# A post-layernorm transformer layer on one core: four places where an instruction or a load stands elsewhere

## The chip, the core and the metric

The kernel runs on one core of a Trainium2 chip (trn2). A core has TensorE (matmul, PE in the profile, its weight loads PEld), VectorE (DVE), ScalarE (ACT), GpSimd (POOL) and SyncE (SP), which here only issues DMAs. Time is the device time of one launch in microseconds, lower is better.

## The reference

```
x  = L0_attn_x                                   # (2, 2048, 256)
qkv = einsum('bsd,dhf->bshf', x, w_qkv) + b_qkv  # 16 heads, q, k, v of 64 each
q = q*cos + rotate_half(q)*sin;  k = k*cos + rotate_half(k)*sin
scores = q @ k.T / sqrt(192) + alibi(head);  causal mask;  weights = softmax(scores)
x = layernorm(x + (weights @ v) @ w_out + b_out)
h = silu((x @ w1.T)*w1_s) * ((x @ w2.T)*w2_s)    # 256 -> 1024
h = gelu((h @ h1.T)*h1_s);  h = gelu((h @ h2.T)*h2_s)      # 1024 -> 1024, twice
x = layernorm(x + (h @ w3.T)*w3_s)               # 1024 -> 256
```

All is float32. The kernel gets its accuracy from splits: a tensor is cast to fp32r (high part), the rest is the low part, and a product is made of two or three matmuls.

## The kernel before

Three blocks follow one another, each with its own program for every engine; a block begins when all engines have ended the one before.

**Projection** (`project`). Eight chunks of 512 tokens (two batch rows, four chunks each). A chunk is a row of units on TensorE: per unit two groups of six matmuls for queries or keys, and, two units late, one group for values, each group in the next of eight PSUM banks. VectorE multiplies each query or key group by rotation tables (L455) and adds the bias of the values (L468); GpSimd subtracts and adds the products (L358, L360), and SyncE and ScalarE store the result, half each (`store_qk`, L249). ScalarE waits for GpSimd before each of its stores, so what stands behind a store in its program waits too. The rotation tables of a chunk are made in the first four chunks: SyncE loads rows of cosine and sine (`load_tables`, L270), ScalarE repeats them four times (`repeat`, L390 and L392, tile `reps`), TensorE turns them (L510), as groups 4 and 5 of the chunk before their own, VectorE copies them out (L483), ScalarE scales them (L399). x is split by ScalarE (L374) and GpSimd (L328).

**Attention** (`attention`). 16 pairs of heads, eight steps each, so 128 steps. A step handles two tiles of 128 queries, a long one (9 to 16 key tiles, growing over the steps) and a short one (8 to 1, shrinking), together always 17. Its work flows over three iterations of the loop. TensorE makes the scores (L968), five units of up to 512 keys for each of two heads, VectorE adds a distance bias and takes the row minimum in one instruction (L888), ScalarE exponentiates and sums (L819), TensorE turns the weights by 128x128 transposes (L979), ScalarE and VectorE copy them out of PSUM (L828, L918), TensorE multiplies by v (L1012). The division by the sum comes last: VectorE takes the reciprocals of the 128x4 sums (L897) and copies each 64 times (L901, tile `inv_rows`), TensorE turns this (L989), ScalarE copies the turned tile out (L838, tile `inv_wide`), and VectorE multiplies (L910, tile `o_turned`). Each step is done in two rounds on every engine. Scores, turned weights and turned reciprocals go through a ring of seven PSUM banks in one fixed order, the list ENTRIES; an entry waits for the copy that frees the bank seven entries back. `by_act` says which engine copies an entry. Order within each engine is written out by hand; nothing is planned at run time. Meanwhile GpSimd prepares the bias and the splits of the next pair (L749, L774, L781) and splits pieces of the feed-forward's weights (L792, L794). SyncE stores each step's output (`store`, L686) and, near the end, loads the feed-forward's first operands into the buffers that attention leaves: `load_next(0)` and, after the last scores, `load_next(1)`, which is 2 MB of attention output and four weight slabs of 512 KB (L691, L697). The block ends for SyncE when these loads and the last stores have landed (L740).

**Feed-forward** (`feed_forward`). Four chunks of 1024 tokens. A chunk begins with the output projection: ScalarE casts attention's output in pieces (`attn_high`, L1251, tile `hb_hi`), VectorE takes the low parts (L1326), four pieces for each half of 512 tokens, and TensorE multiplies (L1449, L1452, L1454), per tile of 128 tokens eight k-steps of three matmuls. Two k-steps use one piece. Then follow layernorm, the gated layer, two layers of 1024x1024 (L1477, L1478) and the last one. Weights that are exact in fp32r need no low part; the kernel tests this at run time.

## Time and profile before

| | |
|---|---|
| runs | 2605.16, 2608.5, 2609.96 us, median 2608.5 |
| profiled execution | 2606.21 us, its span 2604.4 us |
| busy TensorE | 2528.3 us, 97% |
| busy VectorE | 1725.7 us, 66% |
| busy ScalarE | 1368.4 us, 53% |
| busy GpSimd | 699.0 us, 27% |
| DMA | 298.4 MB, mean 115 GB/s |

Projection runs to about 300 us of the span, attention to about 1835, the feed-forward to the end. Times below are microseconds from the span's start. A row of a timeline gives the start and the time of an instruction, or of several alike (x4), and in brackets how long its engine stood idle before it and what ended that. A busy share near 1 does not say that an engine never waits: 3% of this span are 76 us.

### The profile page before, as it was taken

The numbers are of one execution on the slowest core, as the hardware profiler recorded it, in microseconds if no ns is written. First come the engines' busy times: TensorE is split into PE (matmuls) and PEld (weight loads), VectorE is DVE, ScalarE is ACT, GpSimd is POOL, SyncE is SP. The second block draws the span as 40 slices with busy tenths as digits, with TensorE's granted clock in tenths as the row PEclk, the third lists the DMA queues.
The fourth block names the chain that finished last, engine by engine and source line by source line (L and its number), as shares of the span: only waits on it lengthen the run. The fifth ranks groups of instructions, "written<-read, shape, count | busy, mean of one in ns | idle before, by whom it ended". The sixth has DMA issues, their size and how long they took to land. (4 is left out here: it accounts for less than half of the span.)

```text
span 2604.4 us, 57172 instructions
## 1 busy us (share of the span) xinstructions
PE 2528.3 (97%) x22246; PEld 2155.7 (83%) x22246; DVE 1725.7 (66%) x4485; ACT 1368.4 (53%) x2451; POOL 699.0 (27%) x488
## 2 busy tenths in 40 slices
PE   7999799999999999999999999999799999999998
PEld 5788688888888888888888888888688888888887
DVE  7888777777777777777877777777531722723613
ACT  2100266666666666666666666666343444434432
POOL 5666634224314414404413422400110000010000
PEclk9999999999999999999999999999899999999999
DMA  5667612212202212211221221221443544445434
GB/s 175 200 207 232 216 32 86 89 34 88 86 32 90 85 42 80 86 68 62 76 73 58 89 86 34 88 103 34 136 170 144 203 158 175 169 160 199 143 145 147
DMA packets 145281, 298.40 MB, mean 115 GB/s; under 512 B 22132, under 2 KB 65268, under 8 KB 137080
## 3 DMA queue, kind: packets, MB, share of 16 engines
q1 hardware_dynamic: 132440, 277.14, 30.7%
q10 hardware_dynamic: 12576, 17.58, 2.4%
q8 instruction: 185, 3.03, 0.5%
q14 instruction: 80, 0.66, 0.1%
HBM read 198.17 MB, written 96.47 MB: 113 GB/s over the span
## 5 line engine op out<-in xcount | busy, mean ns | idle before, releaser
L828 ACT ACTIVATE long_pt<-ps_ring 128x512 f32<-128x512 f32 (+1 forms) x448 | 243.1, 574 | 457.0 <-PE ps_ring L979 456.1
L888 DVE CUSTOM_DVE_ANT_0 long_rows<-ps_ring,bias,row_min 128x512 f32<-128x512 f32 (+2 forms) x640 | 398.3, 667 | 84.4 <-PE ps_ring L968 84.4
L979 PE MATMUL ps_ring<-ident,long_rows 128*128 128x128 f32 x3200 | 413.3, 278 | 6.4 <-ACT long_rows L819 6.1
L819 ACT ACTIVATE long_rows<-long_rows,row_min 128x1152 f32<-128x1152 f32 (+7 forms) x256 | 415.6, 1636 | 3.1 <-DVE row_min L888 3.1
L1012 PE MATMUL ps_v<-long_pt,v 128*64 128x128 f32 x6400 | 405.7, 277 | 0.0
L1012 PEld LDWEIGHTS ps_v<-long_pt,v 128*64 128x64 f32 x6400 | 344.1, 137 | 72.1 <-issue 63.3
L979 PEld LDWEIGHTS ps_ring<-ident,long_rows 128*128 128x128 f32 x3200 | 344.1, 140 | 59.2 <-issue 56.8
L918 DVE COPY long_pt<-ps_ring 128x512 f32<-128x512 f32 (+1 forms) x448 | 258.0, 600 | 86.4 <-PE ps_ring L979 83.6
L792 POOL CAST piece_hi<-piece 128x512 fp32r<-128x512 f32 x48 | 30.4, 633 | 943.1 <-DVE lo_max L924 485.9
L968 PE MATMUL ps_ring<-high 64*128 64x512 f32 (+2 forms) x1280 | 260.0, 401 | 18.0 <-DVE low L871 11.8
L888 DVE CUSTOM_DVE_ANT_0 long_rows<-ps_ring,bias 128x512 f32<-128x512 f32 x256 | 166.7, 689 | 144.7 <-PE ps_ring L968 144.7
L1301 ACT ACTIVATE hid<-ps_m,s_hid 128x512 f32<-128x512 f32 x128 | 88.3, 690 | 284.0 <-PE ps_m L1478 284.0
L968 PE MATMUL ps_ring<-low,high 64*128 64x512 f32 (+2 forms) x1280 | 233.4, 359 | 0.0
L968 PE MATMUL ps_ring<-high,low 64*128 64x512 f32 (+2 forms) x1280 | 233.3, 359 | 0.0
L455 DVE SCALAR_TENSOR_TENSOR prods<-ps_p,b_qk,tables 128x512 f32<-128x512 f32 x256 | 175.1, 745 | 38.4 <-PE ps_p L529 29.4
L1477 PE MATMUL ps_m<-ha_hi,high 128*128 128x512 f32 x512 | 199.5, 390 | 0.0
L1478 PE MATMUL ps_m<-ha_lo,high 128*128 128x512 f32 x512 | 199.2, 389 | 0.0
L1477 PE MATMUL ps_m<-hb_hi,high 128*128 128x512 f32 x512 | 199.2, 389 | 0.0
L1478 PE MATMUL ps_m<-low,high 128*128 128x512 f32 x512 | 199.2, 389 | 0.0
L819 ACT ACTIVATE short_rows<-short_rows,row_min 128x1024 f32<-128x1024 f32 (+7 forms) x256 | 196.1, 775 | 0.0
L749 POOL TENSOR_SCALAR bias<-rel,slopes 128x1024 f32<-128x1024 f16 (+2 forms) x64 | 176.3, 2764 | 66.1 <-DMA low<-qk_scratch 54.0
L968 PEld LDWEIGHTS ps_ring<-high 64*128 64x128 f32 x1280 | 121.7, 185 | 73.2 <-issue 48.8
(128 smaller groups left out, 4832.2 us busy)
## 6 DMA issues: line engine op xcount, KB each, us to landing
high<-slab_scratch SPq DMA_DIRECT2D x200, 512.0 KB, 4.4
low<-qk_scratch SPq DMA_DIRECT2D x32, 1024.0 KB, 7.3
qk_scratch<-turned_qk SPq DMA_DIRECT2D x256, 64.0 KB, 2.1
qk_scratch<-turned_qk ACTq DMA_DIRECT2D x256, 64.0 KB, 2.3
v_scratch<-v_rows SPq DMA_DIRECT2D x16, 1024.0 KB, 4.4
v<-v_scratch SPq DMA_DIRECT2D x16, 1024.0 KB, 6.3
attn_scratch<-o_turned SPq DMA_DIRECT2D x256, 64.0 KB, 1.6
piece<-in_slabs SPq DMA_DIRECT2D x48, 256.0 KB, 3.8
```

What stands on the lines that cost most here:

```text
L455: op = dve.scalar_tensor_tensor(prods[:, u % 2, 2 * half + f, :], ps[:, n % 8, :], b_qk[:, x, half, g:g + 1], tables[:, x, (f + half) % 2, ...
L749: return pool.tensor_scalar(bias[:, n % 2, head, at], rel[:, at], slopes[:, 2 * n + head:2 * n + head + 1], None, ALU.mult)
L819: act.activation(r, r, ACT.Exp, bias=row_min[:, t, head, last:last + 1], scale=-1.0, accum_out=row_sum[:, kind, head:head + 1]).then_inc(e ...
L828: act.activation(pt[kind][:, head, k0:k0 + k, :], ps[:, bank(e), 0:k * P].rearrange("p (k c) -> p k c", k=k), ACT.Copy).then_inc(out_by_ac ...
L888: dve.tensor_tensor_reduce(rows_of(step, kind)[:, head, k0:k0 + w], ps[:, bank(("s", unit, head)), 0:w], bias[:, of_pair(step) % 2, head, ...
L918: dve.tensor_copy(pt[kind][:, head, k0:k0 + k, :], ps[:, bank(e), 0:k * P].rearrange("p (k c) -> p k c", k=k)).then_inc(out_by_dve, 1)
L968: last = pe.matmul(ps[:, bank(("s", unit, head)), 0:max(2 * P, w)], a[part, m, q], b[part, m, keys], start=i == 0, stop=i == 2)
L979: last = pe.transpose(ps[:, bank(e), j * P:(j + 1) * P], rows_of(step, kind)[:, head, (k0 + j) * P:(k0 + j + 1) * P], ident[:])
L1012: last = pe.matmul(ps_v[d, kind, :], v[:, n % 2, k, d], pt[kind][:, head, k, :], start=k == 0, stop=k == t)
L1301: act.activation(hid[:, n % 2, :], ps_m[:, n % 4, :], ACT.Gelu, scale=s_hid[:, 2 + layer, m:m + 1]).then_inc(gelu_ready, 1)
L1477: pe.matmul(out, wh, hi[:, k, half_cols(half)], start=k == 0, stop=False)
L1478: last = pe.matmul(out, wh, lo[:, k, half_cols(half)], start=False, stop=k == tiles - 1 and not lo_weights)
```

## The change

Five edits.

1. Projection: the tables' rows of chunk 1 are loaded between the weight loads, and those of chunk c+2 in chunk c at unit 4, where those of chunk c+1 were loaded in chunk c at unit 1. ScalarE repeats the rows of chunk c+1 before the first unit's store of chunk c, not before the fourth's. The tiles `x_raw`, `x_hi`, `x_lo` are allocated first.
2. Attention: the 64-fold copy of the reciprocals goes to ScalarE, after its first copy of round 1; the copy of the turned tile out of PSUM goes to VectorE, at the end of its round.
3. Attention, last step: SyncE issues `load_next(1)` before the stores of step 126.
4. Feed-forward: ScalarE's first table load (L1245) stands behind the eight casts of `attn_high`.
5. Feed-forward: TensorE's first tile of each half waits for each of the four pieces when it comes to it, where it waited for two at once.

```diff
@@ by_act
     if e[0] == "i":
-        return True
+        return False
@@ project, sync
             load_w(5)
+            load_tables(1)
             load_w(6)
@@
-                    if i == 1 and c + 1 < TC:
-                        load_tables(c + 1)
+                    if i == 4 and c + 2 < TC:
+                        load_tables(c + 2)
@@ project, scalar
-                    if i == 3 and c + 1 < TC:
+                    if i == 0 and c + 1 < TC:
                         repeat(c + 1)
@@ attention, sync
+                if step == ALL_STEPS - 1:
+
+                    sp.wait_ge(biased, 2 * STEP_UNITS * ALL_STEPS)
+                    load_next(1)
                 if steps(step - 1):
                     store(step - 1)
-                if step == ALL_STEPS - 1:
-
-                    sp.wait_ge(biased, 2 * STEP_UNITS * ALL_STEPS)
-                    load_next(1)
@@ attention, scalar
+            def spread(step):
+
+                act.wait_ge(inverted, step + 1)
+                if steps(step - 1):
+                    act.wait_ge(turned, TURN_PLACE["i", step - 1] + 1)
+                act.activation(inv_rows[:].rearrange("p k (h d) -> p k h d", h=2),
+                               row_inv[:].rearrange("p k (h a) -> p k h a", a=1).to_broadcast([P, 2, 2, DH]),
+                               ACT.Copy).then_inc(inv_spread, 1)
@@ in evacuate
+                    if r and e == round_groups(step, r)[0]:
+                        spread(step)
@@ attention, vector
             def invert(step):
-
                 dve.wait_ge(exped, exps(step, 1, 1))
+                if steps(step - 1):
+
+                    dve.wait_ge(inv_spread, step)
                 dve.reciprocal(row_inv[:], row_sum[:]).then_inc(inverted, 1)
+
+            def copy_inverse(step):
+
+                e = ("i", step)
+                dve.wait_ge(turned, TURN_PLACE[e] + 1)
                 if steps(step - 1):
...
+                    dve.wait_ge(normed, step)
+                dve.tensor_copy(inv_wide[:], ps[:, bank(e), 0:2 * P].rearrange("p (a c) -> p a c", a=2)) \
+                    .then_inc(out_by_dve, 1)
@@
                     evacuate(step, 1, 1)
+                    copy_inverse(step)
@@ feed_forward, scalar
-            act.preload_act_table(ACT.Sqrt)
             def attn_high(c, half):
...
                 attn_high(0, half)
+            act.preload_act_table(ACT.Sqrt)
@@ feed_forward, tensor
+                    def inputs_ready(k):
+                        if k % PIECE_K == 0:
+                            pe.wait_ge(attn_lo_ready, c * 8 + t // HT * 4 + k // PIECE_K + 1)
+
                     for half in range(2):
-                        if t % HT == 0:
-                            pe.wait_ge(attn_lo_ready, c * 8 + t // HT * 4 + 2 * half + 2)
-                        rows_out(t, half, half, at_hi, at_lo, attn_tile, True)
+                        rows_out(t, half, half, at_hi, at_lo, attn_tile, True, None if t % HT else inputs_ready)
```

What stands in a row on an engine, before and after, at three places. In these rows the wait in brackets holds the first instruction of the row. Lines of the changed kernel are a little higher than the old ones.

ScalarE in the projection's first chunk, from the second unit's store or the last weight split on. `reps` is the repeated table rows, `turned_qk` a finished unit. Before the change:

```order
L249 DMA qk_scratch<-turned_qk 32x512 [waits rotated]
L249 DMA qk_scratch<-turned_qk 32x512 x3
L249 DMA qk_scratch<-turned_qk 32x512 [waits rotated]
L249 DMA qk_scratch<-turned_qk 32x512 x3
L374 ACTIVATE x_hi<-x_raw 128x1024 [waits x_loaded_1]
L249 DMA qk_scratch<-turned_qk 32x512 [waits rotated]
L249 DMA qk_scratch<-turned_qk 32x512 x3
L390 ACTIVATE reps<-cos_n 128x512 [waits grouped,table_loaded_1]
L392 ACTIVATE reps<-sin_n 128x512
L249 DMA qk_scratch<-turned_qk 32x512 [waits rotated]
```

The same place after the change:

```order
L382 ACTIVATE low<-w_raw 128x2x128
L391 ACTIVATE reps<-cos_n 128x512 [waits grouped,table_loaded_1]
L393 ACTIVATE reps<-sin_n 128x512
L249 DMA qk_scratch<-turned_qk 32x512 [waits rotated]
L249 DMA qk_scratch<-turned_qk 32x512 x3
L249 DMA qk_scratch<-turned_qk 32x512 [waits rotated]
L249 DMA qk_scratch<-turned_qk 32x512 x3
L375 ACTIVATE x_hi<-x_raw 128x1024 [waits x_loaded_1]
L249 DMA qk_scratch<-turned_qk 32x512 [waits rotated]
```

The two repeats stand ahead of all stores of the chunk, not behind the third unit's.

ScalarE in attention, one step from its second round on to the next step's exponentials. Before the change:

```order
L828 ACTIVATE long_pt<-ps_ring 128x512 [waits turned] x2
L819 ACTIVATE short_rows,row_sum<-short_rows,row_min 128x640 [waits biased,inverted]
L819 ACTIVATE short_rows,row_sum<-short_rows,row_min 128x640 [waits biased]
L828 ACTIVATE long_pt<-ps_ring 128x512 [waits turned]
L828 ACTIVATE short_pt<-ps_ring 128x512 [waits turned] x2
L828 ACTIVATE short_pt<-ps_ring 128x128 [waits turned]
L838 ACTIVATE inv_wide<-ps_ring 128x256 [waits normed,turned]
L819 ACTIVATE long_rows,row_sum<-long_rows,row_min 128x1664 [waits biased,inverted]
```

The same place after the change:

```order
L838 ACTIVATE long_pt<-ps_ring 128x512 [waits turned] x2
L820 ACTIVATE short_rows,row_sum<-short_rows,row_min 128x640 [waits biased,inverted]
L820 ACTIVATE short_rows,row_sum<-short_rows,row_min 128x640 [waits biased]
L838 ACTIVATE long_pt<-ps_ring 128x512 [waits turned]
L828 ACTIVATE inv_rows<-row_inv 128x256 [waits turned,inverted]
L838 ACTIVATE short_pt<-ps_ring 128x512 [waits turned] x2
L838 ACTIVATE short_pt<-ps_ring 128x128 [waits turned]
L820 ACTIVATE long_rows,row_sum<-long_rows,row_min 128x1664 [waits biased,inverted]
```

The instruction on `inv_wide` at the end is gone, one on `inv_rows` stands behind the first copy, and waits for the reciprocal (`inverted`).

VectorE in the same step, from the reciprocal on. Before the change:

```order
L897 RECIPROCAL row_inv<-row_sum 128x4 [waits exped]
L901 COPY inv_rows<-row_inv 128x256 [waits inverted,turned]
L910 TENSOR_TENSOR o_turned<-ps_v,inv_wide 128x256 [waits stored_0,out_by_act,pv_done]
L918 COPY long_pt<-ps_ring 128x512 [waits turned]
L918 COPY short_pt<-ps_ring 128x128 [waits turned]
L888 ISA long_rows,row_min<-ps_ring,bias 128x512 [waits scored]
```

The same place after the change:

```order
L901 RECIPROCAL row_inv<-row_sum 128x4 [waits inv_spread,exped]
L918 TENSOR_TENSOR o_turned<-ps_v,inv_wide 128x256 [waits stored_0,out_by_dve,pv_done]
L926 COPY long_pt<-ps_ring 128x512 [waits turned]
L926 COPY short_pt<-ps_ring 128x128 [waits turned]
L910 COPY inv_wide<-ps_ring 128x256 [waits normed,turned]
L890 ISA long_rows,row_min<-ps_ring,bias 128x512 [waits scored]
```

The copy to `inv_rows` is gone, and a copy out of the ring stands ahead of the next bias additions and waits for TensorE (`turned`).

SyncE's queue at the end of attention. Before the change:

```order
L686 DMA attn_scratch<-o_turned 128x128 [waits normed]
L686 DMA attn_scratch<-o_turned 128x128
L686 DMA attn_scratch<-o_turned 128x128 [waits normed]
L686 DMA attn_scratch<-o_turned 128x128
L691 DMA low<-attn_scratch 128x4096 [waits biased]
L697 DMA high<-slab_scratch 128x1024 x4
L686 DMA attn_scratch<-o_turned 128x128 [waits normed]
L686 DMA attn_scratch<-o_turned 128x128
```

The same place after the change:

```order
L687 DMA attn_scratch<-o_turned 128x128 [waits normed]
L687 DMA attn_scratch<-o_turned 128x128
L692 DMA low<-attn_scratch 128x4096 [waits biased]
L698 DMA high<-slab_scratch 128x1024 x4
L687 DMA attn_scratch<-o_turned 128x128 [waits normed]
L687 DMA attn_scratch<-o_turned 128x128
L687 DMA attn_scratch<-o_turned 128x128 [waits normed]
L687 DMA attn_scratch<-o_turned 128x128
```

The loads stood between the stores of step 126 and of step 127, and stand ahead of both.

## Rows read from the trace of the kernel before

**Rows 1.** page, part 1: engine, busy us, share of the span, instructions.

```profile
PE 2528.3 (97%) x22246; PEld 2155.7 (83%) x22246; DVE 1725.7 (66%) x4485; ACT 1368.4 (53%) x2451; POOL 699.0 (27%) x488
```

**Rows 2.** what TensorE waited for: engine, line, tile <- releaser: us, times, longest us.

```profile
PE ps_acc L1449 <- DVE low L1326: 14.2, 1, 14.2
PE ps_ring L979 <- ACT long_rows L819: 6.1, 17, 0.9
PE ps_ring L968 <- DVE long_pt L918: 4.6, 12, 0.7
```

**Rows 3.** the same view, VectorE.

```profile
DVE long_rows L888 <- PE ps_ring L968: 229.1, 253, 1.7
```

**Rows 4.** timeline, TensorE, projection: start us, us, line, tiles, count [idle before <- releaser].

```profile
39.53 1.09 PE L510 MATMUL ps_p<-ident,reps 128*128 128x128 f32 x4 [6.59 <-ACT reps L392]
42.98 0.46 PE L527 MATMUL ps_p<-x_hi,high 128*128 128x512 f32 x1
...
45.83 0.60 PE L510 MATMUL ps_p<-ident,reps 128*128 128x128 f32 x4
47.66 0.39 PE L527 MATMUL ps_p<-x_hi,high 128*128 128x512 f32 x1
...
77.21 0.63 PE L510 MATMUL ps_p<-ident,reps 128*128 128x128 f32 x4 [1.48 <-DVE prods L455]
```

**Rows 5.** the same view, ScalarE, projection.

```profile
38.77 0.61 ACT L392 ACTIVATE reps<-sin_n 128x512 f32<-128x512 f32 x1
```

**Rows 6.** busy us of each engine in one stretch, granted clock, DMA share, GB/s.

```profile
39.50:43.00 3.50, 3.47 (x11) 2.92 (x12) 0.69 (x1) 0.00 (x0) 3.50 (x4) 0.50 0.29 70
```

**Rows 7.** one line's instructions, L901: count, ns shortest/median/longest, first and last start.

```profile
L901 DVE COPY inv_rows<-row_inv x128: 293/295/1877, 323.6 to 1819.7; 128x256 f32<-128x256 f32 x128
```

**Rows 8.** timeline, four engines, a step of the sixth pair.

```profile
814.83 4.70 POOL L781 TENSOR_TENSOR low<-low,high 128x1024 fp32r<-128x1024 f32 x2
...
817.81 1.87 DVE L901 COPY inv_rows<-row_inv 128x256 f32<-128x256 f32 x1
817.88 0.49 ACT L828 ACTIVATE long_pt<-ps_ring 128x384 f32<-128x384 f32 x1 [1.88 <-PE ps_ring L979]
...
819.83 0.41 PE L989 MATMUL ps_ring<-ident,inv_rows 128*128 128x128 f32 x2 [0.35 <-DVE inv_rows L901]
```

**Rows 9.** groups by line and shape: busy us, mean ns | idle before.

```profile
L918 DVE COPY long_pt<-ps_ring 128x256 f32<-128x256 f32 x48 | 19.8, 415 | 1.7
...
L838 ACT ACTIVATE inv_wide<-ps_ring 128x256 f32<-128x256 f32 x128 | 50.0, 391 | 0.7 <-PE ps_ring L989 0.2
```

**Rows 10.** timeline, TensorE, last step of the first, fourteenth and fifteenth pair.

```profile
407.33 0.38 PE L989 MATMUL ps_ring<-ident,inv_rows 128*128 128x128 f32 x2
...
1636.34 0.38 PE L989 MATMUL ps_ring<-ident,inv_rows 128*128 128x128 f32 x2
...
1730.15 0.38 PE L989 MATMUL ps_ring<-ident,inv_rows 128*128 128x128 f32 x2
```

**Rows 11.** timeline, VectorE and SyncE's queue, end of attention.

```profile
1809.72 0.29 DVE L888 CUSTOM_DVE_ANT_0 short_rows<-ps_ring,bias 128x128 f32<-128x128 f32 x1
...
1821.88 0.43 SPq L691 DMA_DIRECT2D low<-attn_scratch  x1
...
1826.79 0.81 SPq L686 DMA_DIRECT2D attn_scratch<-o_turned  x2
```

**Rows 12.** what SyncE's queue waited for there, same columns as rows 2.

```profile
SPq L740 <- DMA attn_scratch<-o_turned: 7.5, 1, 7.5
```

**Rows 13.** page, part 6: output stores: count, KB each, median us from issue to landing.

```profile
attn_scratch<-o_turned SPq DMA_DIRECT2D x256, 64.0 KB, 1.6
```

**Rows 14.** timeline, ScalarE and VectorE, start of the feed-forward.

```profile
1835.65 1.28 ACT L1245 ACT_TABLE_LOAD   x1 [12.79 <-PEq L564]
1836.94 7.68 ACT L1251 ACTIVATE hb_hi<-low 128x1024 fp32r<-128x1024 f32 x8
1838.03 9.17 DVE L1326 TENSOR_TENSOR low<-low,hb_hi 128x1024 fp32r<-128x1024 f32 x8 [1.93 <-ACT hb_hi L1251]
```

More of the change, by code:

```diff
@@ L144, in flat @@
             return x[:].rearrange("p m a s -> p (m a s)")[:, first:first + size]
+        x_raw = sb("x_raw", [P, 2, KD, BANK])
+        x_hi = sb("x_hi", [P, 2, KD, BANK], F32R)
+        x_lo = sb("x_lo", [P, 2, KD, BANK], F32R)
         w_raw = sb("w_raw", [P, PAIRS, KD, PAIR_COLS])
@@ L730, in _ @@
                             load_piece(n, r + 1)
-                if steps(step - 1):
-                    store(step - 1)
                 if step == ALL_STEPS - 1:
@@ L736, in _ @@
                     load_next(1)
+                if steps(step - 1):
+                    store(step - 1)
             for m in range(2):
@@ L853, in _ @@
                 evacuate(step, 1)
-                copy_inverse(step)
         @block.vector
```

20 lines of the change are left out of this document (4 added, 16 removed).

## The prediction

> **What bounds the kernel now.** I read the page first: TensorE is busy for 2528.3 of 2604.4 us [rows 1], so 76 us is all that a change that leaves every matmul in place can take, and the question is which of its idle time the edits touch. Second, the waits of TensorE [rows 2]: the longest is 14.2 us at L1449, the first matmul of the feed-forward, behind VectorE's L1326; inside attention stand 17 short ones behind ScalarE's exponentials (6.1 us) and 12 behind VectorE's copies L918 (4.6 us). Third, timelines of the four places. VectorE waits 229.1 us for scores [rows 3], so in attention it has room on average; only where one of its instructions is late by itself does TensorE stop. I expect the change to hit four separate stretches, and each is counted from the row that ends last there.
>
> **Projection.** TensorE stands still for 6.59 us before the transposes of the second chunk's tables (39.53), and 1.48 us before those of the third (77.21) [rows 4]. Of ScalarE's two repeats for the second chunk the second ran from 38.77 to 39.38 [rows 5]: they stood behind the split of x and behind the store of the third unit. The profile names VectorE for the second gap; by the chunk order it is again ScalarE's repeats, since VectorE's products had long freed the bank asked for. After the change the repeats stand ahead of the chunk's first store, the tables' rows one chunk earlier in SyncE's queue, so they are done before TensorE asks. The first stall has a second price. In 39.50 to 43.00 the granted clock is 0.50, the 1.2 GHz level [rows 6], after the idle stretch: four transposes and six matmuls took 42.98 - 39.53 = 3.45 us, and the same ten instructions at the upper level 47.66 - 45.83 = 1.83 us [rows 4]. So 1.62 us more goes. Term: 6.59 + 1.62 + 1.48 = 9.7 us. What is next there: VectorE's freeing of banks. It needs two products of some 0.68 us per group where TensorE needs six matmuls of 0.23 us (1.4 us), and with eight banks I find each bank free 1 to 5 us before TensorE asks; so I let the term stand. The two table loads now go ahead of the last two weight loads and of x for the second chunk, and delay these by their issue, about 1 us; the weights are taken by GpSimd after its first turned unit, with over 2 us to spare. Bounds: 6.6 us (a new wait takes the clock's part and the small gap) and 10.5.
>
> **Attention, VectorE's repeat.** The copy L901 moves 128x256 within on-chip memory: 295 ns in the median of 128, 1877 at most [rows 7]. In one step of the sixth pair it took 1.87 us, from 817.81 to 819.68; GpSimd's subtractions L781 ran from 814.83 to 819.53, so it ended as these did, and TensorE's transposes L989 at 819.83 waited 0.35 us for it [rows 8]. ScalarE's copy that began at 817.88 in the same stretch took its usual 0.49 us. What it costs the whole is read from L989 of the last step of each pair [rows 10]: 1730.15 - 1636.34 = 93.81 us is the shortest pair, and 1730.15 - 407.33 = 1322.82 us the time of 14 pairs; 14 x 93.81 = 1313.3. So 9.5 us over 14 pairs is lost, in the second to fourth step of each, and a lost step costs about 0.5 us, more than the recorded waits. The change takes the VectorE copy away from this place. I add 1 us for the same in the first pair. Term: 10.5 us; bounds 4.6 (VectorE's recorded waits at L918 alone, [rows 2]) and 12.
>
> **Attention, the swapped instructions.** ScalarE gives up the copy L838 (391 ns) at the end of a step and takes on a repeat of 128x256 after its first copy of the second round. No row shows that form; the repeat is nearest to L838 itself, and on the other side to VectorE's copy L918 of that width, 415 ns [rows 9]; I take 400. Busy time is thus unchanged. VectorE gives up 295 to 1877 ns and takes 415 from a bank, at the end of its row of copies, where it then waited for scores anyway. Two waits are added. ScalarE waits for the reciprocal: in the step of [rows 8] this is done before L901 starts at 817.81, and ScalarE's first copy starts at 817.88 and the repeat after its 0.49 us; in the timeline of all 128 steps only the very first of attention has the reciprocal late. So it costs nothing, but up to 1 us once in the first step. Behind it stand the copies that free banks and the next exponentials. VectorE's copy waits for the turned inverse, the last thing TensorE does before the next scores, and behind it stand the next bias additions. These need six matmuls (1.4 us) after the transposes; the copy with its signal needs 0.6, so it fits. ScalarE's next exponential no longer stands behind L838's 0.39 us, of which the repeat inside the row gives about half back where ScalarE waits for TensorE between its copies, so I take 0.2 us. It matters once a pair, where TensorE waits 0.3 us for the second exponential of the widest rows (17 waits in [rows 2]): 15 x 0.2 = 3 us. Bounds: -1 (the first step only) and 5.
>
> A rule speaks against this swap. The Trainium skill (VectorE: DVE Perf Modes, "Why PSUM operands drop a tier") says that a copy of 32-bit values out of PSUM can't use the doubled rate that a copy inside SBUF has. The rows agree, 415 ns against 295, and by that rule alone 128 x 0.12 = 15 us would be added to VectorE. The other rule is the same skill's (Advanced Engine Details and Errata, "Mode Summary"): the doubled copy uses a port shared with GpSimd, and the two block each other. By that rule the trace's 1877 ns are such a block, and the stretched L901 agrees.
>
> **End of attention.** SyncE issues the 4 MB of the feed-forward's second operands at 1821.88, behind the wait for step 126's output; the last output's two stores go out at 1826.79, and SyncE then waits 7.5 us for them [rows 11, 12]. A store of that size lands in 1.6 us in the median [rows 13]. The condition for the loads, the last bias addition, was met at 1810.0, so they can now go behind step 125's output at about 1811.7. Issued at 1821.88 they and the last stores were down at 1827.6 + 7.5 = 1835.1, 13.2 us later, so they will be down by 1825, before the last store goes out. Term: 7.5 - 1.6 = 5.9 us. What is late next is the last output itself, which TensorE and VectorE set. Step 126's stores now go behind the loads and land by 1825 too. Bounds: 3 and 6.5.
>
> **Start of the feed-forward.** ScalarE loads a table from 1835.65 for 1.28 us ahead of its first cast at 1836.94; VectorE's low parts start at 1838.03 and TensorE at 1840.54 after two of them [rows 14]. With the table load behind the eight casts the whole row moves 1.28 us, and with one part asked for instead of two by one subtraction, 9.17 / 8 = 1.15 us. TensorE's six matmuls of a part then take 1.28 us at the lower clock level, so the next part is there in time. Term: 2.4 us. Next could be the wait for constants behind the first tile, which is now met 2.4 us sooner against their load. Bounds: 1 and 2.5. The finer waits in later chunks and the order of allocations change nothing that any row shows waiting.
>
> **Sum.** 9.7 + 10.5 + 3 + 5.9 + 2.4 = 31.5 us, against 1 us at most in the first step: I take 31. The profiled execution took 2606.2 us, of which 2604.4 are the span; 2606.2 - 31 = 2575.2. The median of the runs is 2.3 us over the profiled one, so the forecast is 2577.5, which I give as 2577. The lower bounds of the terms add to 6.6 + 4.6 - 1 + 3 + 1 = 14.2, the upper to 10.5 + 12 + 5 + 6.5 + 2.5 = 36.5: 2594 and 2572.
>
> **Rivals.**
> 1. The waits in attention only change hands: ScalarE's copies, now 0.4 us later inside the row, or another VectorE instruction become the ones TensorE waits for. For it: ScalarE's exponentials already stand behind 17 waits. Against it: the shortest pairs exist with a stretched L901 and without loss, so there is slack. The two attention terms (13.5) go: 2590.5.
> 2. The loads' earlier start brings little, since the last stores still meet traffic, and the constants' wait eats the feed-forward's gain. Against it: the loads need at most 13.2 us and have 15.1. Half of 5.9 and all of 2.4 go, 5.3: 2583.
> 3. Slower: the new ring of waits closes. VectorE's reciprocal, ScalarE's repeat, TensorE's transposes and VectorE's copy now follow one another inside each step, and the copy stands in front of the next bias additions. If VectorE has no idle time at that place, each step grows by 0.42 us: 128 x 0.42 = 54 us, 2577 + 54 = 2631. It makes the kernel slower than before from 75 of the 128 steps on. The 229.1 us of waiting [rows 3] is 1.8 us a step, which speaks against it.
> 4. More than counted: the shorter idle stretch ahead of the feed-forward also shortens its time at the lower clock, and the strong ends hold: 2572.
>
> **How the numbers follow.** Forecast 60%, its own range 2573 to 2582; rival 1 17%, rival 2 13%, rival 3 5%, rival 4 5%. The range 2569 to 2594 takes in the first three and the fourth. A measurement of this kernel tells 0.2% (5.2 us) from no change, so faster means under 2603.3: all but rival 3 and a loss that none of them names, 0.92; same 0.03; slower 0.05.
>
> **What would show it.** In the changed profile: no wait of TensorE over 0.5 us at the tables' transposes and no clock of 0.50 there; first scores 9 to 10 us sooner; pairs of 93.4 to 93.9 us all alike, with no wait behind the repeat; SyncE's last wait for stores near 1.6 us; TensorE's first feed-forward matmul some 2.5 us after ScalarE's first instruction there, where it was 4.9. I am wrong in the swap if ScalarE's repeat shows idle time before it that ends with the reciprocal, or if VectorE's first bias addition of a step starts later after the scores than now; and wrong in the end if TensorE is idle 14 us again ahead of the feed-forward.

## The result and the profile after

The changed kernel takes 2567.49 us (median of 4 runs, 2566.89 to 2568.93), the kernel before 2607.76 us in the same comparison: 40.3 us less, ratio 0.9845, 95% interval 0.9829 to 0.9860. The forecast was 2577, its range 2569 to 2594. The direction and the four places were right; the gain is 9 us larger than I made it, and the time lies 1.5 us below the range.

The profiled execution took 2566.9 us. Its page begins so (busy time, share, instructions):

```profile
span 2565.0 us, 57299 instructions
PE 2517.7 (98%) x22246; PEld 2152.8 (84%) x22246; DVE 1715.2 (67%) x4485; ACT 1361.8 (53%) x2451; POOL 697.2 (27%) x488
```

TensorE's idle time fell from 76 us to 47. Its waits, against [rows 2]:

```profile
PE ps_ring L977 <- DVE low L873: 11.8, 1, 11.8
PE ps_p L502 <- DMA sin_n<-in_sin: 7.7, 1, 7.7
PE ps_acc L1460 <- DVE low L1335: 6.3, 1, 6.3
PE ps_m L1488 <- DVE hid L1425: 5.4, 4, 1.3
PE ps_p L511 <- ACT reps L393: 2.0, 1, 2.0
PE ps_ring L988 <- ACT long_rows L820: 1.4, 2, 0.9
PE ps_ring L977 <- DVE long_pt L926: 0.7, 1, 0.7
```

The wait ahead of the feed-forward went from 14.2 to 6.3 us, the waits for the tables' repeats from 8.9 to 2.0, those for the exponentials from 17 with 6.1 us to 2 with 1.4, those for VectorE's copies from 12 with 4.6 us to 1 with 0.7. The 11.8 us at the start of attention, which no edit touches, stayed. Busy TensorE fell by 10.6 us although it does the same work: matmuls at the lower clock count as busy for longer, and so do waits too short for a row of their own (both below).

**Projection.** Where TensorE stood still for 6.59 us [rows 4], the timeline of TensorE now shows the tables' transposes right behind the last matmul, and the granted clock (in the last row, from a view of windows, the third number from the end) is 1.00 where it was 0.50 [rows 6]:

```profile
31.15 0.39 PE L530 MATMUL ps_p<-x_hi,high 128*128 128x512 f32 x1
31.38 0.60 PE L511 MATMUL ps_p<-ident,reps 128*128 128x128 f32 x4
...
31.40:34.90 3.50, 3.50 (x19) 2.92 (x18) 2.86 (x5) 1.06 (x1) 3.50 (x5) 1.00 0.60 144
```

**Attention.** The turned inverses of the last step of pair 0 and of pair 14 in TensorE's timeline, as in [rows 10]:

```profile
394.00 0.38 PE L998 MATMUL ps_ring<-ident,inv_rows 128*128 128x128 f32 x2
...
1699.69 0.38 PE L998 MATMUL ps_ring<-ident,inv_rows 128*128 128x128 f32 x2
```

1699.69 - 394.00 = 1305.7 us for 14 pairs, where it was 1322.8 [rows 10]. Each of these pairs now takes 93.23 to 93.27 us; the shortest of before took 93.81. ScalarE's repeat, all 128 by its line, takes 407 ns (I had taken 400), and its one wait for the reciprocal is in the first step:

```profile
L828 ACT ACTIVATE inv_rows<-row_inv x128: 407/407/415, 311.8 to 1790.2; 128x256 f32<-128x256 f32 x128
its engine sat idle before it (us, times) until:
  DVE row_inv L901: 1.6, 1
```

VectorE's copy of the turned tile fills idle time. In a step of the sixth pair VectorE's first bias addition starts 1.00 us after TensorE's first scores, before the change (821.62 - 820.62) as after it (803.17 - 802.17), and still waits for those scores, 0.47 us where it was 0.81:

```profile
820.62 0.49 PE L968 MATMUL ps_ring<-high 64*128 64x512 f32 x2 [0.39 <-DVE long_pt L918]
821.62 0.69 DVE L888 CUSTOM_DVE_ANT_0 long_rows<-ps_ring,bias 128x512 f32<-128x512 f32 x1 [0.81 <-PE ps_ring L968]
...
802.17 0.50 PE L977 MATMUL ps_ring<-high 64*128 64x512 f32 x2
803.17 0.69 DVE L890 CUSTOM_DVE_ANT_0 long_rows<-ps_ring,bias 128x512 f32<-128x512 f32 x1 [0.47 <-PE ps_ring L977]
```

**End of attention and start of the feed-forward.** First SyncE's timeline, then all engines:

```profile
1781.01 2.35 SPq L698 DMA_DIRECT2D high<-slab_scratch  x4
1789.55 6.99 SPq L687 DMA_DIRECT2D attn_scratch<-o_turned  x4
...
1795.30 0.42 DVE L918 TENSOR_TENSOR o_turned<-ps_v,inv_wide 128x256 f32<-128x256 f32 x1 [3.29 <-PE ps_v L1021]
1798.36 0.06 DVE L1325 MEMSET ones_f<- 128x1 f32 x1 [2.64 <-PEq L565]
1799.11 7.69 ACT L1259 ACTIVATE hb_hi<-low 128x1024 fp32r<-128x1024 f32 x8 [7.56 <-POOLq L1242]
1801.57 0.55 PE L1460 MATMUL ps_acc<-high,hb_hi 128*128 128x256 f32 x1 [6.32 <-DVE low L1335]
```

The slab loads go out 14.3 us ahead of the last output's product (1795.30), where all the loads went out 3.5 to 4.5 us ahead of it (1826.34) [rows 11], and the last wait of SyncE for stores is 1.2 us where it was 7.5 [rows 12]; from the last output to the block of the feed-forward it is 1798.36 - 1795.30 = 3.06 us, where it was 9.37. ScalarE's first cast does not start with the block: its idle time ends with L1242 in GpSimd's queue, one of the signals that mark the inputs as loaded, 0.75 us after VectorE's first instruction. No row of before shows that, since the table load [rows 14] covered it.

Where the time went in the two profiled executions, from the same landmarks:

```
stretch                                        before     after   change   forecast
start to the first scores                      309.05    297.25   -11.80       -9.7
first scores to pair 0's last step              98.28     96.75    -1.53  }
pairs 1 to 14                                 1322.82   1305.69   -17.13  }   -13.5 (+1 at most)
pair 15                                         91.90     91.32    -0.58  }
last step to the last output                     4.29      4.29     0
last output to the feed-forward's block          9.37      3.06    -6.31       -5.9
block to its first matmul                        4.83      3.21    -1.62  }    -2.4
first matmul to the end                        763.86    763.43    -0.43  }
sum                                                               -39.4        -31
```

### The profile page after: what moved, and what is told of

It reads as the page before. It is cut to its first block and busy times, and to the rows that moved or that the text cites. A ratio compares the mean times of both kernels' runs of the same rounds, so it can differ in the third digit from the quotient of the medians.

```text
span 2565.0 us, 57299 instructions
## 1 busy us (share of the span) xinstructions
PE 2517.7 (98%) x22246; PEld 2152.8 (84%) x22246; DVE 1715.2 (67%) x4485; ACT 1361.8 (53%) x2451; POOL 697.2 (27%) x488
## 5 line engine op out<-in xcount | busy, mean ns | idle before, releaser
L977 PE MATMUL ps_ring<-high 64*128 64x512 f32 (+2 forms) x1280 | 260.0, 402 | 12.9 <-DVE low L873 11.8
```

What stands on the lines that cost most here:

```text
L977: last = pe.matmul(ps[:, bank(("s", unit, head)), 0:max(2 * P, w)], a[part, m, q], b[part, m, keys], start=i == 0, stop=i == 2)
```

## Experiments

My theory for the 8 us beyond the forecast: the exponentials that start sooner are worth 0.55 us in each pair and not 0.2, the projection's stall has two small companions, and a part of what goes varies from one execution to the next. The rival: the whole gain in attention is the copy beside GpSimd, whose cost I had read too low. Each kernel below is the kernel before with the one edit shown, if nothing else is said. This table holds what their traces gave (us; the last column is the median against that of the kernel before on the same chip, which holds the scatter of both; the times of the stretches are of one execution each):

```
kernel                 first    pairs    last output  block to   median against
                       scores   1 to 14  to block     1st matmul the kernel before
before (profiled)      309.05   1322.82   9.37        4.83
before_again           311.72   1326.21   9.55        4.82       one run, 2611.8
after                  297.25   1305.69   3.06        3.21       -40.3
swap_alone             312.56   1305.59  10.41        4.82       -21.1
repeat_on_scalar       309.34   1316.80   9.68        4.81       -10.7
turned_on_vector       310.32   1318.64   9.34        4.83       -10.9
split_subtractions     309.69   1313.55   9.03        4.82       -15.0
projection_alone       296.82   1326.93   9.09        4.82       -12.1
loads_ahead_of_stores  305.60   1325.79   3.06        4.82        -7.9
feed_forward_start     309.23   1324.27   9.13        3.20        -2.0
loads_only             305.70   1327.54   8.91        4.82       one run, 2607.0
repeats_only           297.56   1326.67   8.91        4.83       one run, 2598.4
signals_first          296.09   1305.49   3.06        2.41       -44.0
busy_in_gaps           296.19   1305.72   3.05        2.42       -44.8
```

The diffs below are shortened: they leave out waits and access patterns.

**swap_alone.** The two moves in attention together:

```diff
 # ScalarE, behind its first copy of the second round
+act.activation(inv_rows, row_inv repeated, ACT.Copy)
 # VectorE
-dve.tensor_copy(inv_rows, row_inv repeated)
+dve.tensor_copy(inv_wide, ps[bank of the turned inverse])    # ScalarE's before
```

> The kernel before with the attention swap alone (ScalarE makes the repeat, VectorE copies it turned). Theory, two terms: the copy that was stretched beside GpSimd is gone (9.5 us over pairs 1 to 14) and ScalarE's exponentials start sooner (0.55 us a pair, 7.7 us), so pairs 1 to 14 take 93.26 us each and the whole -19 us, -18 to -20. Rival A: the gain in attention also needs what the other edits do (the tables' buffers moved), then less than -15. Rival B, the terms of my prediction: -13.5.

Measured: ratio 0.9918 (0.9901 to 0.9934), pairs of 93.24 to 93.27 us, 1305.6 us for 14, as in the changed kernel. Attention's gain is the swap's alone; rivals A and B fall. The median fell by 21.1 us, 1 more than the theory's range.

**repeat_on_scalar**, only the two lines on `inv_rows` of that diff; ScalarE keeps the copy of the turned inverse too.

> The kernel before with only the repeat moved to ScalarE; ScalarE also keeps the copy of the turned inverse, so it has 0.4 us more a step. Theory: the stretched copies are gone, -9.5 to -10.5 us, pairs all of 93.8 us; the waits of TensorE for ScalarE's exponentials stay (6 us in 17 waits) or grow. Rival (the whole gain in attention comes from the copy beside GpSimd): pairs of 93.3 us, -17 us or more.

Measured: ratio 0.9962 (0.9948 to 0.9976). All pairs take 94.05 to 94.07 us, and TensorE's waits for ScalarE stay as they were:

```profile
PE ps_ring L987 <- ACT long_rows L819: 6.0, 17, 0.9
```

The differences between pairs are gone with the stretched copy, but each pair is 0.24 us longer than the shortest of before: the sixth step of a pair takes 11.89 us for 11.72 and the seventh 12.05 for 11.97. So the rival (93.3 us) falls, and ScalarE's 0.41 us more a step do show at TensorE, which the theory (pairs of 93.8 us) did not have.

**turned_on_vector**, only the line on `inv_wide` of that diff; VectorE keeps the repeat.

> The kernel before with only the copy of the turned inverse moved to VectorE; VectorE also keeps the repeat. Theory: ScalarE's exponentials start 0.4 us sooner, so the last three steps of each pair lose 0.08, 0.20 and 0.27 us: -8 us, -6.5 to -9; the stretched copies stay as they are (up to 1.9 us beside GpSimd's subtractions), and pairs still differ. Rival 1 (exponentials are worth 0.2 us a pair): -3 us. Rival 2: VectorE, with 0.42 us more in each step, makes the stretched copy cost more, then 0 or slower.

Measured: ratio 0.9956 (0.9942 to 0.9970). In pairs 1 to 14 the last three steps take 11.61, 11.76 and 11.82 us where they took 11.71, 11.97 and 12.10: 0.59 us a pair. The stretched copies stay, by the repeat's line in this kernel:

```profile
L891 DVE COPY inv_rows<-row_inv x128: 293/295/1908, 325.1 to 1815.7; 128x256 f32<-128x256 f32 x128
...
who waited for it (us, times):
  PE ps_ring L990: 3.7, 11
```

and in this execution they cost 1318.6 - 14 x 93.26 = 13.0 us (93.26 is a pair of swap_alone), so that the 14 pairs are only 4.2 us shorter than in the profiled kernel before. That looks like rival 2, but the kernel before itself scatters as far (before_again, below), so rival 2 is not shown, and rival 1 falls.

**split_subtractions.** GpSimd's work only:

```diff
-last = pool.tensor_tensor(b[:, m, cols], b[:, m, cols], a[:, m, cols], ALU.subtract)
+for at in range(cols.start, cols.stop, S // 8):      # four of 128x256 for one of 128x1024
+    part = slice(at, at + S // 8)
+    last = pool.tensor_tensor(b[:, m, part], b[:, m, part], a[:, m, part], ALU.subtract)
```

> The kernel before with each of GpSimd's 60 subtractions of 128x1024 cut into four of 128x256; nothing else. Theory: VectorE's copy waits until the GpSimd instruction that runs ends, so a copy beside them takes at most 0.3 + 0.74 us and not 1.88; the lost 9.5 us shrink to 0 to 4: -5 to -9 us. Rival (the copy waits as long as GpSimd works at all, or is slowed in proportion): copies of 1.9 us and more stay, and the time stays within 1.5 us.

Measured: ratio 0.9945 (0.9928 to 0.9961). GpSimd's 240 pieces take 741 ns each, 27 us more in all, and VectorE's copy takes at most 0.87 us beside them, not 1.88. GpSimd's group by form, and the copy's line with minimum, median and maximum:

```profile
L783 POOL TENSOR_TENSOR low<-low,high 128x256 fp32r<-128x256 f32 x240 | 169.1, 741 | 1.3
...
L903 DVE COPY inv_rows<-row_inv x128: 293/295/1109, 324.4 to 1811.1; 128x256 f32<-128x256 f32 x128
```

(The 1109 is beside another GpSimd instruction, L749; see the last section.) All 14 pairs take 93.81 to 93.85 us, 1313.6 in all. So beside the subtractions the copy waits for the one that runs and no longer, the rival falls, and the price of the contention in the profiled execution of before is 1322.8 - 1313.6 = 9.3 us: the 9.5 of the prediction hold. What the swap adds to that is 1313.55 - 1305.59 = 8.0 us, 0.57 a pair. The median fell by more than this trace explains, which the next run takes up.

**before_again**, the kernel before once more.

> The kernel before once more, for a second trace. Theory: how many of VectorE's copies fall beside GpSimd's subtractions differs from one execution to the next, and so does the time to the first scores by 1 to 3 us; so pairs 1 to 14 take 1319 to 1330 us and the shortest pair again 93.8 us. Rival: all of it repeats within 0.5 us, and the changed kernel's 11.8 us at the first scores are the edit's alone.

Measured: pairs 1 to 14 take 1736.19 - 409.98 = 1326.2 us, the shortest 94.28, so none was free of it here; first scores at 311.72 us. TensorE's timeline at the second and third chunk's tables, against [rows 4]:

```profile
38.69 1.09 PE L510 MATMUL ps_p<-ident,reps 128*128 128x128 f32 x4 [6.86 <-ACT reps L392]
...
77.91 0.63 PE L510 MATMUL ps_p<-ident,reps 128*128 128x128 f32 x4 [2.12 <-ACT reps L392]
```

With the traces of kernels that leave attention as it was there are seven: 1322.8, 1324.3, 1325.8, 1326.2, 1326.7, 1326.9 and 1327.5 us. The one that I read for the prediction is the lowest. Without the contention it is 1313.6, so it costs 9.3 to 14 us, 12.6 in the middle. Against that middle of 1326.2 the repeat's move alone gives 9.4 us, the other's alone 7.6 and both 20.6; of the 3.6 us over their sum 3.3 are what ScalarE's longer row costs in repeat_on_scalar (1316.80 - 1313.55), and 0.4 are that the stretched copies cost 13.0 us in turned_on_vector and not 12.6. The first scores of the eight traces with the old projection start at 305.6 to 312.6 us, 309.5 in the middle, and of the two that have all its edits and attention's start as it was (after, projection_alone) at 297.3 and 296.8. The rival falls in both.

**projection_alone**, all edits up to the first scores.

> The kernel before with the projection's edits alone (tables' rows loaded a chunk sooner, repeats ahead of the chunk's first store, x's buffers allocated first). Theory: the changed kernel's 11.8 us at the first scores are 9.7 us of removed stall and clock, 0.4 us of a wait I left out at the fourth chunk, and the rest is how the first microseconds happened to run, so here the first scores start 9.5 to 11 us before those of the kernel before, and the time falls by 10 us. Rival: the edits are worth 12 us or more each time.

Measured: ratio 0.9954 (0.9937 to 0.9971), -12.1 us; first scores at 296.82. That is 12.7 us ahead of the middle of the eight, 8.8 ahead of the earliest and 15.7 ahead of the latest. My 9.5 to 11 was too small; the rival has the usual size, though not each time. These 12.7 us are a difference of two medians of a few executions, so their last microsecond is not shown.

**loads_only** and **repeats_only** divide it:

```diff
+load_tables(1)                # loads_only: ahead of the last weights, and two
-if i == 1 and c + 1 < TC:     # chunks ahead in the loop
-    load_tables(c + 1)
+if i == 4 and c + 2 < TC:
+    load_tables(c + 2)
...
-if i == 3 and c + 1 < TC:     # repeats_only, ScalarE
+if i == 0 and c + 1 < TC:
     repeat(c + 1)
```

> The kernel before with only the tables' rows loaded a chunk sooner; the repeats stay behind the third unit's store and the split of x. Theory: the stall of 6.9 us before the second chunk's tables stays at 5 us or more, because ScalarE's place for the repeats sets it; the first scores start at 306 to 312 us. Rival: the landing of the rows sets it, and the stall goes.

> The kernel before with only the repeats moved ahead of the chunk's first store; the tables' rows are issued where they were. Theory: ScalarE waits at the moved place for the rows, which are issued behind the first unit's store, so the stall of 6.9 us shrinks to 2 to 5 us but stays, and ScalarE's stores go out later. Rival: the place alone is enough, and the first scores start at 297 us as with both.

Measured, TensorE's waits up to 290 us, loads_only first:

```profile
PE ps_p L511 <- ACT reps L393: 8.3, 4, 5.2
```

```profile
PE ps_p L510 <- ACT reps L392: 2.4, 2, 1.9
...
PE ps_p L510 <- DVE prods L455: 0.4, 1, 0.4
```

With the loads alone the stall stays at 5.2 us and the first scores start at 305.7, which is no gain that can be told: loads_ahead_of_stores, with the old projection, has 5.25 us and 305.6. With the repeats' place alone the stall is gone (297.56). Here I was wrong: ScalarE does wait for the rows at its new place, but has them in time:

```profile
27.72 0.63 ACT L390 ACTIVATE reps<-cos_n 128x512 f32<-128x512 f32 x1 [7.90 <-DMA sin_n<-in_sin]
28.57 4.09 ACTq L249 DMA_DIRECT2D qk_scratch<-turned_qk  x6
```

They are done at 28.9 us and TensorE asks at some 31. ScalarE's 7.9 us of waiting there cost nothing at TensorE. So nearly all of this term is the place of the repeats; the earlier loads add at most the two waits of 0.4 us that are left at the third and fourth chunk.

**loads_ahead_of_stores.**

```diff
+if step == ALL_STEPS - 1: ...; load_next(1)
 if steps(step - 1): store(step - 1)
-if step == ALL_STEPS - 1: ...; load_next(1)
```

> The kernel before with the feed-forward's second loads ahead of step 125's stores, alone. Theory: -6.3 us between the last output and the start of the feed-forward's block (9.4 to 3.1 us), SyncE's last wait for stores 1.2 to 1.6 us where it was 7.5, and the feed-forward then takes 763.9 us as before: -6.3 us. Rival: GpSimd's or another engine's end becomes the bound and the gain is half, -3 us.

Measured: ratio 0.9971 (0.9962 to 0.9981), and 3.06 us from the last output to the block as in the changed kernel; 6.3 us against the profiled kernel before. The part of the median beyond that lies within the scatter of before. The theory held, the rival fell.

**feed_forward_start.**

```diff
-act.preload_act_table(ACT.Sqrt)                          # now behind the eight casts
-pe.wait_ge(attn_lo_ready, c * 8 + t // HT * 4 + 2 * half + 2)
+pe.wait_ge(attn_lo_ready, c * 8 + t // HT * 4 + k // PIECE_K + 1)   # per input part
```

> The kernel before with the table load behind the casts and one input part per wait, alone. Theory: of 2.4 us TensorE's start gains 1.6 us (4.9 to 3.3 us after the block's start), because ScalarE's first cast then stands behind GpSimd's signals for the loads, 0.75 us; total -1.6 us, hardly to be told in the time, so it is read from the trace. Rival (the 0.75 us in the changed kernel came from the other edits): -2.4 us.

Measured: ratio 0.9996 (0.9986 to 1.0006), no change that a measurement tells. The trace shows 3.20 us from block to first matmul for 4.83, and the reason in place (all engines):

```profile
1837.10 0.06 DVE L1316 MEMSET ones_f<- 128x1 f32 x1 [8.70 <-PEq L564]
1837.84 2.95 ACT L1250 ACTIVATE hb_hi<-low 128x1024 fp32r<-128x1024 f32 x3 [13.35 <-POOLq L1233]
```

So 1.6 us, with ScalarE 0.74 us late by GpSimd's signals: theory held.

**signals_first**, the changed kernel with two more edits:

```diff
 # GpSimd, start of the feed-forward
+for i in range(4): pool.sem_inc(attn_loaded[i], 16)      # was behind the others
 pool.memset(eps[:], EPS)
 # ScalarE, start of attention
-act.preload_act_table(ACT.Exp)
```

> The changed kernel with two more edits: at the start of the feed-forward GpSimd gives its signals for the loaded inputs before its others (ScalarE's first cast stood 0.75 us behind them), and ScalarE's table load of 1.28 us ahead of attention's first casts is left out, since the projection's own load is of the same table. Theory: TensorE's first feed-forward matmul comes 0.75 us sooner after the block's start, the first scores 1.28 us sooner after theirs: -2.0 us, 2565.5. Rival: in either place VectorE's own row is next, and less than 0.7 us comes of both together.

Measured: 2565.35 us (2564.66 to 2566.76), ratio to the kernel before 0.9829 (0.9815 to 0.9842). ScalarE's first cast of attention now starts with the block, and so does the feed-forward's:

```profile
292.12 1.27 ACT L844 ACTIVATE high<-low 128x1280 fp32r<-128x1280 f32 x1 [58.58 <-PEq L136]
296.09 0.79 PE L976 MATMUL ps_ring<-high 64*128 64x512 f32 x2 [10.55 <-DVE low L872]
...
1796.96 7.68 ACT L1258 ACTIVATE hb_hi<-low 128x1024 fp32r<-128x1024 f32 x8 [6.76 <-PEq L565]
1799.42 0.55 PE L1459 MATMUL ps_acc<-high,hb_hi 128*128 128x256 f32 x1 [5.51 <-DVE low L1334]
```

The wait for the first scores is 10.5 us for 11.8, and 2.41 us lie between block and first matmul for 3.21. But TensorE's first 24 matmuls there run at the lower clock, 0.213 us from one to the next, in the changed kernel the first 16, where it is 0.12 us at the upper one. It began sooner, and the clock rose no sooner after the block's start; eight more at the lower level are 8 x 0.09 = 0.7 us, nearly the whole 0.8 that the earlier signals gave. From the first matmul to the end it is 764.1 us, 0.65 more than in the changed kernel, which points the same way, though this stretch scatters from 763.1 to 764.1 over all the traces. So most of the 1.5 us by which the span is shorter is the table load. Against the changed kernel this rests on two separate comparisons whose intervals overlap; only the traces separate them.

**busy_in_gaps**, signals_first with TensorE at work in the gaps:

```diff
+for i in range(18): pe.matmul(ps[:, n % 8, :], ...)      # end of the projection
+for i in range(20): pe.transpose(ps_v[:, 0, :], ident, ident)   # start of attention
+for i in range(5): pe.matmul(ps_m[:, 1, :], ...)         # start of the feed-forward
```

> signals_first with TensorE kept at work in the two gaps between the parts: 18 matmuls behind the projection's last, 20 transposes ahead of the first scores and 5 matmuls ahead of the feed-forward's first, whose results nobody reads. It tests that the lower clock behind an idle stretch, and not the wait alone, has a price. Theory: the granted clock stays at its upper level behind both gaps, so the 3.4 us that the first step of attention takes over the others shrink by 1.5 to 3 us and the feed-forward's first 16 matmuls take 1.4 us less: -2 to -4 us beside signals_first. Rival: the clock falls all the same, since some idle time stays in each gap: 0, or a loss by the added work.

Measured: 2564.54 us (2563.28 to 2565.73), ratio 0.9823 (0.9810 to 0.9837). Windows behind the first scores and over the five added matmuls (the granted clock stands ahead of the DMA share); the row above "..." is signals_first's first window:

```profile
296.09:300.09 4.00, 4.00 (x24) 3.55 (x26) 2.34 (x8) 1.55 (x3) 3.75 (x5) 0.54 1.01 404
```

```profile
296.19:300.19 4.00, 3.70 (x30) 2.62 (x30) 3.03 (x12) 1.61 (x4) 3.75 (x5) 1.00 1.03 418
1796.66:1799.08 2.42, 2.42 (x6) 1.47 (x6) 1.73 (x5) 2.42 (x3) 0.10 (x1) 0.50 0.22 59
```

Behind the first gap the clock stayed up, and the first step took 14.44 us for 15.13: 0.7 us is the price of the lower clock there, less than I expected. In the other thirteen traces this step takes 15.0 to 16.0 us, so 14.44 lies outside the draw. That other engines set a part of that step is likely and was not tried. Behind the second it was down before the added matmuls began, as 3.1 us of the gap lie ahead of the block where nothing was added. So the clock has a price of its own behind an idle stretch, 0.7 us at this place, and the spans differ by 0.8 us, less than my 2 to 4. This is the fastest kernel of the study, by less than its comparison with signals_first can tell.

## Why the prediction was right, and where it was wrong

The step that failed is the term for the swapped instructions, "It matters once a pair ... 15 x 0.2 = 3 us", and with it the bounds, which added up to less than the gain.

**The swapped instructions: right in mechanism, wrong in size, and the largest miss.** I took 0.2 us for the last step of each of 15 pairs, 3 us, with 5 as the bound. The runs show that it matters in three steps of every pair, 0.09, 0.20 and 0.28 us in the last three, 0.57 a pair: 8.0 us over 14 pairs (split_subtractions against swap_alone), and 9.1 with the first and the last pair. Two readings led there. I halved ScalarE's 0.39 us for the repeat inside the row, but with and without the repeat there (swap_alone, turned_on_vector) the last three steps differ by 0.04 us together. This is the smaller part of the miss, 0.28 for 0.2 us in the last step. And I counted recorded waits, 17 of them. The waits in the other steps stand in no list, because they are shorter than what the timeline keeps apart and lie inside a merged row. The sixteen transposes of the widest rows in the seventh and the eighth step of the sixth pair, first the kernel before and then the changed one:

```profile
859.01 2.17 PE L979 MATMUL ps_ring<-ident,long_rows 128*128 128x128 f32 x16
...
870.82 1.09 PE L979 MATMUL ps_ring<-ident,long_rows 128*128 128x128 f32 x8
872.21 1.06 PE L979 MATMUL ps_ring<-ident,long_rows 128*128 128x128 f32 x8 [0.29 <-ACT long_rows L819]
```

```profile
840.48 1.98 PE L988 MATMUL ps_ring<-ident,long_rows 128*128 128x128 f32 x16
...
852.10 2.18 PE L988 MATMUL ps_ring<-ident,long_rows 128*128 128x128 f32 x16
```

2.17 against 1.98 is 0.2 us that no list of waits has; the next step's recorded wait became another hidden one. The distances between the turned inverses, from which I took the pairs' lengths, held the answer: 11.71, 11.97 and 12.10 us in the last three steps against 11.60. After the swap they are 11.63, 11.78 and 11.82.

**The repeat beside GpSimd: right**, in cause and place, and in size for the execution that I read: 9.3 us over 14 pairs by split_subtractions, 9.5 forecast, and 1.0 in the third and fourth step of the first pair as assumed. The kernel with cut subtractions shows the mechanism directly. The Trainium skill (SBUF — State Buffer, "shared port pair") says of the ports that VectorE and GpSimd share that they are held for the whole of one instruction; by that rule cutting the instruction shortens the block. The subtractions' rows agree (1.88 us at most before the cut, 0.87 after); those of L749 do not (last section). The dearer copy out of a bank, 425 ns in the changed kernel, cost nothing that shows, as assumed: VectorE's next instruction waits for TensorE's scores all the same.

**From the profiled execution to the median: wrong.** I added the 2.3 us by which the median of before lay over its profiled execution, as if the changed kernel kept them. But the execution that I read was the mildest of seven in its contention, and the changed kernel's median is only 0.6 us over its profiled one. That is 1.7 us of the miss. That the 2.3 us were more of what the change removes fits the seven traces, but it is an argument, not a measurement. That the profiled execution was a mild one is the luck of the draw.

**Projection: right in cause, 2.1 us short.** The stall of 6.59 us and the price of the clock behind it are as forecast. Missing are a stop at the fourth chunk, 0.4 us (0.36 in loads_only and in repeats_only, none in the changed kernel), 0.4 us ahead of TensorE's first work (8.04 and 7.68), and 1.2 us in the first chunk. From TensorE's first work to the stall it was 24.9 us in the profiled kernel before, 23.6 to 24.9 in the seven others with the old projection and 23.7 in the changed one. That is the draw and not the edit: TensorE's matmuls start 0.43 us apart at first and 0.23 later, as at the lower and the upper clock, and the pace rises 11.2 us after its first work in the kernel before, 8.9 in the changed one. In repeat_on_scalar, with the same projection as before, it rises after 11.2 us too and the stretch is 24.9; in loads_ahead_of_stores after 8.2, and it is 23.6. The windows show how many matmuls started in the same 3 us, the kernel before first, then the changed one:

```profile
16.00:19.00 3.00, 3.00 (x9) 2.32 (x8) 2.24 (x6) 2.93 (x14) 0.00 (x0) 1.00 1.00 397
...
16.00:19.00 3.00, 3.00 (x13) 2.46 (x12) 2.99 (x6) 2.94 (x14) 0.00 (x0) 1.00 1.03 397
```

(The view has the granted clock at 1.00 in both, since the trace's record of it starts only with that rise.) Other executions lose more elsewhere, up to 6.9 us in the stall and 2.1 at the third chunk. My upper bound of 10.5 for a term of which one execution had shown one value was too narrow. And I credited both edits where the place of the repeats is enough.

**End of attention: right**, 6.3 us for 5.9, since the last stores keep SyncE 1.2 us and not 1.6. **Start of the feed-forward: 1.6 us for 2.4**, since I took ScalarE to be free once its table load was gone and did not ask what it waits for besides. The 0.4 us behind it are within what that stretch scatters. The constants' wait is not among TensorE's waits in the changed kernel; in busy_in_gaps, where TensorE starts sooner still, one for `s_down` shows with 0.3 us. **The rivals** 1 to 3 did not come. The ring of waits never closes: bias additions start as soon after the scores as before, and ScalarE's repeat waits for the reciprocal once in 128 steps. Rival 4 was the right side, but its 2572 went by bounds that were themselves too narrow: summed, 36.5 for 39.4 in the trace.

The first step lost 0.1 us, not 1 (15.11 us from the first scores to the first turned inverse, 15.01 before).

## What to carry to other kernels

Where a step repeats, take the price of a wait from the lengths of the steps against the shortest one, not from the list of waits: merged rows hide what is short. What varies between executions of the old kernel and is removed by the change goes with all its scatter, so two or more traces of before should set such a term and its bounds. When something at the front of a queue is removed, look for the next thing that the same instruction waits for, as its wait was invisible behind the first.

## What the runs showed of the hardware

- The price of VectorE's copy beside GpSimd differs from one execution to the next, 9.3 to 14 us over the same 14 pairs in seven traces. The copies that meet a subtraction, and how early in it, differ between the traces; what shifts them was not looked for. Kernels without it repeat their pairs within 0.1 us.
- Beside a subtraction of 128x1024 VectorE's copy ended 0.15 us behind the subtraction's end, wherever in it the copy began. Beside GpSimd's L749 (128x1024 from 16-bit values, 2.85 us each) it depends on where the copy begins. In the nine traces with this copy on VectorE, 85 copies that began 0.02 to 0.95 us after the start of such an instruction were let go 1.25 to 1.28 us after its start; 27 that began 0.96 to 1.80 us after it took their usual 0.29 us; and 4 that began 1.89 to 2.17 us after it were held to 2.99 to 3.01, which is 0.15 us behind its end. Three that began within its first 0.05 us were not held. An example of the first kind from the kernel before (604.77 + 0.50 - 604.02 = 1.25), and the one of the last kind from split_subtractions (324.44 + 1.11 - 322.56 = 2.99), which is its 1109 ns:

```profile
604.02 2.84 POOL L749 TENSOR_SCALAR bias<-rel,slopes 128x1024 f32<-128x1024 f16 x1 [3.02 <-DMA low<-qk_scratch]
604.77 0.50 DVE L901 COPY inv_rows<-row_inv 128x256 f32<-128x256 f32 x1
...
322.56 2.85 POOL L749 TENSOR_SCALAR bias<-rel,slopes 128x1024 f32<-128x1024 f16 x1
324.44 1.11 DVE L903 COPY inv_rows<-row_inv 128x256 f32<-128x256 f32 x1
```

  So this instruction blocks the copy in two stretches with a free one between them. Why is not shown.
- Starting TensorE 0.8 us sooner behind a gap gave next to nothing: it did eight more matmuls at the lower level. In the first step of attention the lower level cost 0.7 us (14.44 us for 15.13); in four traces, split_subtractions among them, the clock fell a second time within it (granted clock 0.50 from 321.00 to 324.40), and the step took 16.0 us. Twenty transposes and eighteen matmuls in a gap kept the clock up; five in the other gap, begun after 3.1 us of idle time, did not.
- Leaving out a table load whose table was there already is worth its whole 1.28 us at TensorE.
